# Opening merged into one block by quarters, weights requested one block early, output by quarters, new planned orders in layers 0 and 1

## The edit

The opening normalisation and the attention inputs become one block, `inputs`, that goes quarter by quarter. ScalarE writes the first bf16 term with the bias and casts the second, and VectorE makes the remainders and the third. The first half's terms are stored in that block, the second half's in layer 0's block, from the buffers of sets 1 and 2. Weights for the inputs and for layer 0's first scan block are requested there at the start; those for layer 1 during layer 0's end, those for layers 2 and 3 during the normalisation ahead of them. The output is stored by quarters in layer 3's block, as each is joined. The planned times of layer 0's block and of layer 1's are others, and layer 1's router weights are requested first. In this cut most planned times, removed functions (shown above) and repeated arguments are left out.

```diff
...
+        self.ahead = self.sb("ahead", [P, 768])
...
-def start(core, x_in):
...
-def residual_norm(core, name):
+def residual_norm(core, name, ahead):
...
+            ahead.load(sp)
...
 PERIOD = 44.0
 PLAN_ATT = {
-    "q": (3.88, 0.80), "k": (-0.00, -3.02), "v": (5.37, 1.59), "exp_k": (0.98, -1.86), "relu_k": (1.52, -0.11),
-    "exp_q": (6.24, 2.05), "relu_q": (6.77, 4.58), "less_k": (3.19, -1.17), "K": (4.35, 0.58), "less_q": (13.24, 11.61),
...
+    "q": (4.60, 2.30), "k": (0.00, -3.04), "v": (7.68, 5.39), "exp_k": (1.40, -1.73), "relu_k": (2.79, 0.87),
+    "exp_q": (6.09, 3.32), "relu_q": (6.62, 3.86), "less_k": (2.36, 0.28), "K": (4.78, 2.68), "less_q": (15.62, 15.11),
...
 PLAN_NET = {
-    "f0": (8.46, 6.16), "f1": (9.25, 12.33), "f2": (10.74, 13.12), "f3": (11.53, 13.92), "h0": (10.05, 9.51),
-    "h1": (10.60, 13.31), "h2": (11.72, 14.10), "h3": (12.51, 14.90), "ff": (15.51, 19.38), "gelu_ff": (22.14, 22.75),
...
+    "f0": (8.48, 6.88), "f1": (11.56, 9.96), "f2": (13.05, 10.76), "f3": (13.84, 14.64), "h0": (9.75, 9.21),
+    "h1": (12.54, 10.95), "h2": (14.03, 13.09), "h3": (14.83, 15.63), "ff": (16.24, 20.93), "gelu_ff": (23.01, 24.30),
...
 PLAN_CHUNK = {
-    "search": (10.34, 14.80, 15.01, 18.78, 18.99, 22.65, 22.86, 29.45, 31.73, 36.64, 37.86, 39.71, 42.80, 48.77, 51.26, 54.14),
-    "maximum": (12.12, 15.22, 17.08, 19.20, 20.26, 23.42, 24.48, 29.86, 32.17, 37.06, 38.27, 40.77, 43.22, 49.19, 51.67, 54.55),
-    "negate": (55.92,), "turn": (59.40,), "turn_copy": (60.83,),
-    "weigh": (69.73, 69.93, 72.01, 73.22, 75.52, 76.94, 78.15, 78.36, 80.43, 82.23, 83.50, 86.59, 90.48, 90.68, 92.98, 95.05),
-    "weight": (70.77, 71.62, 72.46, 73.92, 75.93, 77.36, 78.57, 79.42, 80.85, 82.71, 84.04, 87.01, 90.89, 91.74, 93.39, 95.46),
-    "use": (76.01, 77.23, 80.93, 84.00, 87.09, 90.97, 95.55, 116.29), "out": (117.36,), "sums": (129.64,), "log": (132.28,),
-    "inverse": (151.79,)}
+    "search": (15.53, 19.73, 24.21, 24.41, 30.59, 32.88, 35.16, 37.81, 40.51, 42.80, 44.89, 50.28, 53.36, 53.57, 56.45, 56.65),
+    "maximum": (17.36, 20.14, 24.62, 25.68, 31.60, 33.33, 36.00, 38.23, 40.93, 43.22, 45.30, 51.42, 53.78, 54.84, 56.86, 58.05),
+    "negate": (59.42,), "turn": (60.13,), "turn_copy": (60.55,),
+    "weigh": (63.52, 71.29, 71.50, 74.38, 76.67, 78.95, 80.38, 81.60, 83.09, 84.30, 86.59, 89.10, 91.18, 91.39, 94.49, 103.74),
+    "weight": (64.50, 72.34, 73.18, 74.80, 77.09, 79.37, 80.80, 82.02, 83.50, 84.88, 87.01, 89.95, 92.40, 93.25, 95.16, 105.37),
+    "use": (79.45, 80.67, 83.38, 87.09, 89.39, 91.68, 108.02, 115.79), "out": (119.65,), "sums": (129.64,), "log": (132.28,),
+    "inverse": (151.05,)}
...
+                def load_ones(i):
+                    for par in range(2):
+                        row = 64 * par + ROWS
+                        sp.dma_start(ks[i][row:row + 1, :, :], ones[:, :]).then_inc(ones_landed, 16)
+
                 def sets():
                     for n in range(BUFS, len(SETS)):
                         yield chunk(2 * (n - BUFS) + 1, "use", PAIRS - 1) + 2
                             sp.dma_start(qs[n % BUFS][row:row + 1, j % 2, c * BANK:(c + 1) * BANK],
                                          negb[m % 2][4 * j:4 * j + 4, :]).then_inc(maxima_landed[m % 2], 16)
 
-                sp.dma_start(wa[:, :], w_att[0]).then_inc(att_landed, 16)
-                sp.dma_start(col[:, :, :], cols).then_inc(cols_landed, 16)
                 load_set(0)
                 sp.dma_start(wf1[:, :], w_f1[0]).then_inc(f1_landed, 16)
                 sp.dma_start(wf2[:, :, :], w_f2[0]).then_inc(f2_landed, 16)
                 sp.wait_ge(ones_set, 1)
-                for i in range(BUFS):
-                    for par in range(2):
-                        row = 64 * par + ROWS
-                        sp.dma_start(ks[i][row:row + 1, :, :], ones[:, :]).then_inc(ones_landed, 16)
-                load_set(1)
-                load_set(2)
+                load_ones(0)
+                for p in range(3):
+                    for i in range(2):
+                        stacks.store(sp, 1, i, p)
+                sp.wait_ge(stacks.stored[1], stacks.all_stored)
+                for n in range(1, BUFS):
+                    load_ones(n)
+                    load_set(n)
                 in_order(block_weights(), sets(), maxima_rows())
...
-def attention_inputs(core, w_qk, w_v, cols, v_bias, q_dram, k_dram, values, later, w_out, out_dram, out_w):
...
+class InputWeights:
+    def __init__(self, core, ctx):
+        sb = lambda name, shape: core.sb(name, shape, F32, ctx)
+        self.wqk, self.wv, self.col, self.vb = sb("wqk", [P, 2 * D]), sb("wv", [P, D]), sb("colqk", [P, 2]), sb("vb", [P, D])
+        self.qk_landed, self.v_landed = core.sem("in_qk_landed"), core.sem("in_v_landed")
+    def load(self, sp, a):
+        sp.dma_start(self.wqk[:, :], a["F0_qk"]).then_inc(self.qk_landed, 16)
+        sp.dma_start(self.col[:, :], a["F0_qk_cols"]).then_inc(self.qk_landed, 16)
+        sp.dma_start(self.wv[:, :], a["F0_v"]).then_inc(self.v_landed, 16)
+        sp.dma_start(self.vb[:, :], a["F0_v_bias"].partition_broadcast(P)).then_inc(self.v_landed, 16)
+class Stacks:
+    def __init__(self, core, q_dram, k_dram, qs, ks, first):
+        self.drams, self.orders = (q_dram, k_dram), (Q_PARTS, K_PARTS)
+        self.part = [first, [[stack[1][:, 0, :], stack[1][:, 1, :], stack[2][:, 0, :]] for stack in (qs, ks)]]
+        self.stored = [core.sem(f"stacked{h}") for h in BOTH]
+        self.all_stored = 2 * TERMS * 16
+    def store(self, sp, h, i, p):
+        rows = self.drams[i][h].rearrange("g j (t d) x -> t (g j) d x", d=HD)
+        for t in range(TERMS):
+            if self.orders[i][t] == p:
+                sp.dma_start(rows[t], self.part[h][i][p]).then_inc(self.stored[h], 16)
+def inputs(core, x_in, loads, weights, stacks, full, values, later, w_out, out_dram, out_w):
+    sem = lambda n: core.sem(f"in_{n}")
+    x_landed, built = [sem(f"x_landed{c}") for c in range(QUARTERS)], sem("built")
+    ready, first_done, rest_done, second_done, third_done, v_ready, v_done = (
+        sem(n) for n in ("ready", "first_done", "rest_done", "second_done", "third_done", "v_ready", "v_done"))
+    values_set, w_out_set = sem("values_set"), sem("w_out_set")
+    norm = QuarterNorm(core, "start_norm")
+    slot = lambda c: core.slot[c // 2][c % 2]
+    bank = lambda c, i: norm.banks[c][i]
+    part = lambda c, i, p: stacks.part[c // 2][i][p][:, c % 2 * QUARTER:c % 2 * QUARTER + QUARTER]
+    bias = lambda i: weights.col[:, i:i + 1]
+    with nc.Block() as block:
+        @block.sync
+        def _(sp):
+            for c in range(QUARTERS):
+                sp.dma_start(quarter(core.x, c), quarter(x_in, c)).then_inc(x_landed[c], 16)
+            loads(sp)
+            sp.wait_ge(w_out_set, 1)
+            for j in range(GH):
+                sp.dma_start(w_out[32 * j:32 * j + HD, :, :], out_dram[j]).then_inc(out_w, 16)
+            for p, done in enumerate((first_done, second_done, third_done)):
+                for i in range(2):
+                    sp.wait_ge(done, 2 + i + 1)
+                    stacks.store(sp, 0, i, p)
+            sp.wait_ge(stacks.stored[0], stacks.all_stored)
+        @block.gpsimd
+        def _(pool):
+            link = chained(pool, built)
+            link(nc.gpsimd.memset(core.ident[:, :], 0.0))
+            link(nc.gpsimd.memset(core.mean_w[:, :], 1.0 / D))
+            link(nc.gpsimd.affine_select(out=core.ident[:, :], in_=core.ident[:, :], compare_op=ALU.not_equal,
+                                         fill=1.0, base=0, pattern=[[-1, P]], channel_multiplier=1))
+            link(nc.gpsimd.tensor_tensor(core.centre_w[:, :], core.ident[:, :], core.mean_w[:, :], ALU.subtract))
+            link(nc.gpsimd.memset(core.eps[1e-6][:, :], 1e-6))
+            link(nc.gpsimd.memset(core.eps[1e-5][:, :], 1e-5))
+            link(nc.gpsimd.memset(core.one[:, :], 1.0))
+            nc.gpsimd.memset(w_out[:, :, :], 0.0).then_inc(w_out_set, 1)
+            nc.gpsimd.memset(values[:, :, :, HD:32], 0.0).then_inc(values_set, 1)
+            pool.wait_ge(values_set, 1)
+            nc.gpsimd.memset(values[:, :, :, HD:HD + 1], 1.0).then_inc(values_set, 1)
+        @block.tensor
+        def _(pe):
+            pe.wait_ge(built, 4)
+            def centre(c):
+                pe.wait_ge(x_landed[c], 16)
+                norm.centre(pe, c)
+            def queries_and_keys(c):
+                if c == 0:
+                    pe.wait_ge(weights.qk_landed, 32)
+                pe.wait_ge(norm.scaled, c + 1)
+                for i in range(2):
+                    product(nc, bank(c, i), [(weights.wqk[:, i * D:(i + 1) * D], quarter(core.xn, c))]).then_inc(ready, 1)
+            def attention_values(h):
+                pe.wait_ge(rest_done, 2 * h + 2)
+                for t in range(KT):
```

(293 more changed lines are left out.)

232 lines of the change are left out of this document (58 added, 174 removed), and 14 rows, old and new, of tables (PLAN_ATT, PLAN_NET).

## The program it belongs to

```python
x = L0_attn_x                                   # 2048 tokens of 128
xn = _layernorm(x, axis=-1)
x = x + _L0_attn_ref(xn, ...) + _L0_ffn_ref(xn, ...)
xn = _layernorm(x, axis=-1)
x = x + _L1_attn_ref(xn, ...) + _L1_ffn_ref(xn, ...)
xn = _layernorm(x, axis=-1)
x = x + _L2_attn_ref(xn, ...) + _L2_ffn_ref(xn, ...)
xn = _layernorm(x, axis=-1)
x = x + _L3_attn_ref(xn, ...) + _L3_ffn_ref(xn, ...)

# _L0_attn_ref: 8 blocks in a scan, each on all tokens
q, k, v = x @ Wq + bq, x @ Wk + bk, x @ Wv + bv
Q, K = elu(q) + 1.0, elu(k) + 1.0
Z = 1.0 / (Q * sum(K)[:, None, :] + 1e-6)
attn = gelu((Q * sum(K * v)[:, None, :] * Z) @ Wo + bo)
x = _layernorm(attn + x, ...)
x = _layernorm(gelu(gelu(x @ Wf1 + bf1) @ Wf2 + bf2) + x, ...)

# _L0_ffn_ref: softmax attention, 16 heads of 8, 1024 tokens a sequence, then 8 routed experts
attn = softmax(q @ k.T / sqrt(8)) @ v
```

## Where the time went without the edit

| | before |
|---|---|
| median of 3 runs | 1824.28 us (1817.33 to 1830.55) |
| the profiled execution | 1828.21 us, span 1826.5 us |
| TensorE busy | 1686.7 us (92%), mean granted clock 0.96 |
| VectorE, ScalarE busy | 1314.1 us (72%), 1240.6 us (68%) |
| opening, 0 to 54 us | TensorE 23.32 us busy, VectorE 23.78, ScalarE 12.93 |
| layer 0's block, from 54 us | attention weights of scan blocks requested at 205.94 and 302.01 us: 96.07 us for two periods, 48.03 each |
| layer 3, from 1690 us | TensorE 124.64 of 137 us, VectorE 119.29 |

### Profiler output for the unedited kernel

The page is one execution under the profiler, slowest core; times in us unless marked ns, Lnnn a source line. Parts: engine busy times, 40 slices in busy tenths (PEclk is TensorE's granted clock), DMA queues, the critical chain, the costliest instruction groups (busy, mean ns, idle before and its releaser), DMA issues. The chain is left out here.

```text
span 1826.5 us, 19512 instructions
## 1 busy us (share of the span) xinstructions
PE 1686.7 (92%) x6936; PEld 695.3 (38%) x6944; DVE 1314.1 (72%) x1815; ACT 1240.6 (68%) x1607; POOL 107.7 (6%) x151
## 2 busy tenths in 40 slices
PE   5699999999999999997999799997898999897998
PEld 2133333333333333332444366553233333333665
DVE  4677777777777777761433238865999999995997
ACT  2488888888888888885434376344886757762663
POOL 1000111111100111021000100000000000000000
PEclk7799999999999999999899889998999999998999
DMA  3400101010000100001331121120444534441000
GB/s 117 122 6 13 24 13 24 12 24 12 18 18 7 30 1 12 7 1 47 61 69 58 34 60 48 40 41 14 141 153 155 167 133 165 146 156 35 1 1 24
DMA packets 52026, 100.79 MB, mean 55 GB/s; under 512 B 8151, under 2 KB 21558, under 8 KB 51780
## 3 DMA queue, kind: packets, MB, share of 16 engines
q1 hardware_dynamic: 51930, 99.54, 18.7%
HBM read 91.55 MB, written 7.87 MB: 54 GB/s over the span
## 5 line engine op out<-in xcount | busy, mean ns | idle before, releaser
L785 DVE TENSOR_REDUCE best<-quad 128x2 f32<-128x1024 f32 x256 | 309.7, 1221 | 130.4 <-PE quad L575 128.0
L699 ACT ACTIVATE weights<-quad 128x1024 f32<-128x1024 f32 x256 | 255.4, 1027 | 28.9 <-PE quad L600 28.5
L108 PE MATMUL quad<-xn,l_w1s 128*128 128x512 f32 x288 | 150.4, 630 | 11.5 <-DMA l_w2s<-in_F_w 7.1
L2545 ACT ACTIVATE l_hid<-quad,l_w1s 128x512 f32<-128x512 f32 x112 | 74.9, 686 | 98.9 <-PE quad L108 98.2
L617 PE MATMUL quad<-weights,values 128*32 128x512 f32 x1024 | 136.4, 605 | 0.4 <-ACT weights L699 0.4
L2407 PE MATMUL quad<-l_st,ident 128*128 128x512 f32 x256 | 119.4, 594 | 5.8 <-DVE l_st L2611 5.8
L108 PE MATMUL quad<-q,wf 128*128 128x512 f32 x256 | 121.5, 607 | 0.7 <-DVE mk L756 0.3
L2453 PE MATMUL quad<-l_hid,l_w2s 128*128 128x512 f32 x224 | 109.0, 621 | 14.0 <-DVE l_hid L2642 14.0
L108 PE MATMUL quad<-hid,wf 128*128 128x512 f32 x256 | 116.6, 599 | 0.0
L643 ACT ACTIVATE hid<-quad,col 128x512 f32<-128x512 f32 x128 | 84.7, 686 | 21.7 <-PE quad L108 21.5
L108 PE MATMUL quad<-sq_all,mean_w 128*128 128x512 f32 x176 | 95.8, 642 | 1.8 <-ACT sq_all L1334 0.9
(11 more groups left out here) (384 smaller groups left out, 3025.2 us busy)
## 6 DMA issues: line engine op xcount, KB each, us to landing
l_bs<-xd_dram SPq DMA_DIRECT2D x32, 512.0 KB, 5.1
l_c_rows<-xd_dram SPq DMA_DIRECT2D x32, 512.0 KB, 4.9
l_cs<-comb SPq DMA_DIRECT2D x28, 512.0 KB, 4.8
end_cs<-comb SPq DMA_DIRECT2D x32, 256.0 KB, 3.9
l_cs<-comb SPq DMA_DIRECT2D x32, 256.0 KB, 3.4
wf<-in_L_f SPq DMA_DIRECT2D x16, 256.0 KB, 2.7
l_w1s<-in_F_w SPq DMA_DIRECT2D x28, 129.0 KB, 2.1
l_w2s<-in_F_w SPq DMA_DIRECT2D x28, 128.0 KB, 2.2
```

The lines of the kernel that those rows point to most:

```text
L108: last = nc.tensor.matmul(out[:, c:c + BANK], lhsT, rhs[:, c:c + BANK], start=(n == 0), stop=(n == len(pairs) - 1))
L699: nc.scalar.activation(weights[p % BUFS][:, slot, :, :].rearrange("p a t -> p (a t)"), doubles.of("weigh", m, i), ACT.Exp, scale=scale).th ...
L785: nc.vector.tensor_reduce(heads[:, :, slot, qt, c], doubles.of("search", m, i).rearrange("p (a t) -> p a t", a=2), AX.X, ALU.max).then_inc ...
L2545: nc.scalar.activation(hid[j % HIDS][:, f, :], ring.of("hidden", j, f), ACT.Gelu, bias=w1s[p][:, F + f:F + f + 1]).then_inc(hidden_read, 1)
```

## A guess before measuring

It took one chain to set the end in the opening and joints, and no engine alone to forbid a shorter steady period. Opening, joints and output, 40.5 us, gave about 1784 us; 8 us for order made 1776, range 1750 to 1797.

## Measured

New time over old: 0.9757, so faster.

The changed kernel takes 1780.23 us (median of 4 runs, 1777.95 to 1781.78) against 1824.78 us (4 runs, one more than in the table above), a ratio of 0.9757 (95% interval 0.972 to 0.9794). The profiled execution's span fell from 1826.5 to 1776.2 us, by 50.3 us where the medians fell by 44.6.

What follows compares the result with a forecast made beforehand.

Steps and rivals of the forecast that it cites:

- Opening: Before layer 0's block: VectorE ends near 28.5 us, then a barrier, first product near 30 us, 27 us less.
- Weights ahead of layers 1, 2 and 3: Joints ahead of these layers: TensorE's waits for weights of 8.11, 5.13 and 8.15 us shrink by 3, 2.5 and 5.5 us.
- Output by quarters: End of the kernel: three of four quarter transfers of the output lie under the last products, gaining 2.5 us.
- The new order in layer 0's block: Steady stretch of layer 0's block: exponentials put into the wait around the reciprocal gain 8 us over sixteen periods, wide margin.
- the credit of 0.5 us a period: Layer 0's block: each of sixteen periods, measured at 48.03 us, was taken to shorten by 0.5 us.
- no engine alone forbids a shorter period: Layer 0's steady stretch: TensorE shows as full, ScalarE busy 88.05 of 100 us, VectorE 74.32, so periods could shrink.
- The new order in layer 1: Layer 1: its changed planned order was counted as a gain of zero.
- The rival that it is slower after all: Score buffers held longer: sixteen periods grow 3 us each, layer 1 by 10, total 1842 us; chance 0.02 slower by over 1%.

## Afterwards

### Why the prediction was right, and where it was right by chance

The forecast was 1776 us, 0.973 of the time before; measured were 1780.23 us, 0.9757. **The main cause is the opening**: the first product of layer 0's block starts at 29.34 us instead of 56.79, 27.45 of the 50.3 us by which the profiled span fell. Three of its parts were taken back, each alone. With all stores ahead of the barrier again that product started 12.0 us later (about 9.4 without 2.7 us that the edit itself waited); with the three bf16 terms of q and k made on VectorE alone, 7.3 us later; with the weights requested only after three quarters were normalised, 6.6 us later. Each was measured with the others kept, so the three show that each part counts, and not how the 27.45 us divide. Two parts were not put back alone: the merged block that goes quarter by quarter, and the wait for the scan's own weights, which before were requested behind the barrier (at 53.96, product at 56.79).

- **Opening, 27 us forecast: right, the last step in part by luck.** The prediction counted VectorE's remaining operations at a measured duration, let it end near 28.5 us and put a barrier behind it, with the first product near 30; they came at 28.19 and 29.34. But what ended the barrier in the changed kernel was the landing of the first half's stores, issued until 25.93 us and waited for until 28.9. The prediction named these stores and gave them no time. Where VectorE did end the barrier (the split on VectorE alone), the product followed it by 0.32 us, here by 1.15; the two chains happened to end within 0.8 us of each other.
- **Weights ahead of layers 1, 2 and 3, 11 us forecast (3, 2.5 and 5.5): right.** TensorE's waits fell from 8.11 to 4.89 us, from 5.13 to 2.43 and from 8.15 to 2.74: 11.3 us. What stays ahead of layers 2 and 3 is the barrier. The two normalisations as a whole became another 1.7 us shorter, at a higher granted clock (0.78 to 0.88 and 0.68 to 0.86).
- **Output by quarters, 2.5 us forecast:** from the last sum into x to the end 5.40 became 3.63 us, 1.8.
- **The new order in layer 0's block, 8 us gain forecast: wrong, it lost 7.07.** The step that failed was the credit of 0.5 us a period, sixteen times: it read the new plan for what it puts into ScalarE's wait, and not for what the moved instruction itself waits for. The exponential that fills ScalarE's wait needs a weigh product, the product of q and k that also reads the rows of maxima, and that one was moved to 2.97 plan units after the turned maxima are copied (63.52 against 60.55), where it had 8.90 (69.73 against 60.83). The four small transfers that carry the maxima took 2.42 us to issue and some more to land, so TensorE stood some 0.40 us in each period, and the period grew from 48.03 to 48.51 us. With the old order put back the block took 791.33 us instead of 798.76; with the new order kept, and only that product waiting for the two transfers that it reads, 790.01. So the loss was this wait.
- **That no engine alone forbids a shorter period, the ground for that credit: not borne out.** TensorE was shown full, 100.00 of 100 us, and the prediction set that aside as a modelled figure. Two different orders, once no product waits, end at the same 48.03 and 48.04 us, with TensorE again shown busy for 500.00 of 500 us. No run gained anything from filling ScalarE's wait; that TensorE sets the period is argued from this and not shown by itself.
- **The new order in layer 1, counted as zero: wrong, the layer became 11.8 us shorter.** With layer 1's old order put back and the early weights kept, the layer took 207.76 us, between 213.20 and 201.40. So some 6.4 us belong to the new order, of which 4.27 are TensorE's idle time (9.89 to 5.62 us). The other 5.4 are TensorE's clock, and their cause is open. The shorter wait ahead of the layer explains little of them: before, the clock was at 0.50, the 1.2 GHz level, from 1023 to 1039 us, and in the layer's first 14 us the mean was 0.54, with the early weights 0.57. The Trainium skill, "TensorE: Matmul & The Clock Gate", Part 1, says that "the default state is throttled, and activity releases the throttle"; the trace agrees for this first stretch, whose level falls in the idle time and returns under work. The gain lies in a second stretch 32 us into the layer, 0.60 before and 1.00 with the early weights, in which the clock fell while TensorE was shown busy with 32 products of 4 columns each. In six traces of the changed kernel's layer 1 the layer took 201.00 to 204.62 us, so that some 3 us of the 11.8 may be chance.
- **The rival that it is slower after all, 3 us more in each period and 10 more in layer 1: ruled out.** The period did grow, by 0.48 us, for a reason that the rival did not name, and layer 1 shrank.

So the total was hit by luck, with two errors that nearly cancel: 15 us too optimistic in layer 0's block, 11.8 too pessimistic in layer 1. Layer 2 and layer 3 were 2.7 and 2.2 us shorter, and layer 0's end, without its shorter wait, 1.5 us longer. This is not explained: in the traces of kernels with the same code these stages varied by 3 to 5 us.

### What to carry to other kernels

When an instruction is moved forward into another engine's idle time, look at what it waits for: how long its inputs' transfers take to issue and land behind the point where they are requested, and whether the gap in the plan is larger than that. Where one engine is shown full and another waits, do not count on a gain from filling the waiting one; here there was none. An opening that ends in a barrier is sized by what must land or finish ahead of it, so ask of each store and each operation whether the other side needs it at once, and give each chain into the barrier a time of its own; here leaving half of the stores for later gave some 9 us and cost nothing that shows in the block that took them over.

### What was not expected of the hardware

- Four transfers of 1 KB of maxima each take about 0.6 us each to issue (2.42 us for four) in SyncE's queue, so what waits for all four waits long: with the two that are read first at the front and on their own semaphore, a stall of 0.40 us in each period went, and the block became 8.75 us shorter. What the issue order and the semaphore each gave was not separated.
- Stages whose code is the same differ by steps of about 3 us from one kernel's trace to another's, with the clock. Layer 3 took 130.98 us with a granted clock of 1.00 (the changed kernel) or 133.85 with 0.98 (with layer 1's old order), and layer 1 201.40 with 0.96 or 204.61 with 0.94 (with all stores in the opening). With the opening's weights late the first product came 6.6 us later, but the whole span 14.8, with such a step in layer 0's end, layer 1 and layer 3. A change worth a few us is better read from its stage than from the whole.
